# A fused sequence network on one core: wkv tail in its own PSUM bank beside the next row's levels, both routers picked together, each engine's steps in a table of its own

**Trace summary.** One profiled execution on the slowest core, in us unless ns is written; L12 is line 12 of the kernel. 1 busy time (PEld: TensorE's weight loads), 2 busy tenths in 40 slices (PEclk: granted clock), 3 DMA queues, 4 the chain that ended last, 5 costly groups with the idle time before them and its releaser, 6 DMA issues. The chain is left out here.

```text
span 1350.9 us, 23548 instructions
## 1 busy us (share of the span) xinstructions
PE 963.9 (71%) x7728; PEld 615.9 (46%) x7728; DVE 868.2 (64%) x2541; ACT 561.4 (42%) x1435; POOL 597.6 (44%) x468
## 2 busy tenths in 40 slices
PE   4677687868778687878777786877645499999800
PEld 1344344444345354444435354444422388888600
DVE  4536758585766858486776759585553377777556
ACT  1132433434243333434333332424232388888625
POOL 1113425345252725345261624435142256666676
PEclk8888988889797988879897888878665699999955
DMA  9900010101010110101010000101000123333166
GB/s 194 177 28 9 24 36 21 38 10 39 8 39 8 39 41 14 39 8 39 8 39 31 20 37 14 38 0 53 1 9 7 46 81 89 102 97 101 49 206 179
DMA packets 48460, 68.12 MB, mean 50 GB/s; under 512 B 6390, under 2 KB 31296, under 8 KB 48288
## 3 DMA queue, kind: packets, MB, share of 16 engines
q1 hardware_dynamic: 31776, 48.40, 14.4%
q0 software_dynamic: 8192, 14.97, 3.4%
q10 hardware_dynamic: 8448, 4.20, 1.0%
HBM read 31.49 MB, written 38.01 MB: 51 GB/s over the span
## 5 line engine op out<-in xcount | busy, mean ns | idle before, releaser
L493 POOL DMA_INDIRECT parts<-tile_out,tile_dest x128 | 136.7, 1068 | 96.0 <-issue 67.8
L1338 POOL DMA_INDIRECT slots_in<-x_rows,slot_scatter x128 | 130.0, 1016 | 48.1 <-issue 39.5
L1297 POOL TENSOR_TENSOR gn_rstd<-gn_var,powers 128x8 f32<-128x8 f32 x16 | 26.3, 1646 | 264.9 <-DVE gn_var L1143 264.9
L1116 DVE COPY_PREDICATED att<-mask,wkv_banks 128x512 f32<-128x512 uint32 x112 | 81.3, 726 | 95.4 <-PE wkv_banks L737 93.8
L1303 POOL TENSOR_TENSOR mixed<-mixed,x_in 128x512 f32<-128x512 f32 x80 | 91.8, 1162 | 92.3 <-DVE mixed L1076 92.3
L447 DVE TENSOR_TENSOR act_low<-act_h,act_high 128x512 fp32r<-128x512 f32 x128 | 85.3, 687 | 54.3 <-ACT act_high L397 54.3
L1297 POOL TENSOR_TENSOR rc<-rc_sq,powers 128x32 f32<-128x32 f32 x16 | 92.8, 5799 | 52.2 <-DVE rc_sq L1169 52.2
L737 PEld LDWEIGHTS wkv_banks<-recep,key 64*64 64x64 f32 x3072 | 57.5, 139 | 127.1 <-issue 126.0
L1297 POOL TENSOR_TENSOR ln_rstd<-ln_var,powers 128x4 f32<-128x4 f32 x48 | 48.3, 1007 | 150.2 <-DVE ln_var L1153 75.1
L737 PE MATMUL wkv_banks<-recep,key 64*64 64x64 f32 x3072 | 69.4, 229 | 62.3 <-DVE key L1106 38.5
L695 PE MATMUL mix<-lora,lora_bz 128*128 128x512 f32 x128 | 70.1, 632 | 12.1 <-ACT lora L873 12.1
(11 more groups left out here) (279 smaller groups left out, 2662.9 us busy)
## 6 DMA issues: line engine op xcount, KB each, us to landing
slots_in<-empty_slot SPq DMA_DIRECT2D x8, 1040.0 KB, 22.0
tile_in<-slots_in SPq DMA_DIRECT2D x32, 260.0 KB, 2.7
parts<-no_output SPq DMA_DIRECT2D x16, 512.0 KB
part_in<-parts SPq DMA_DIRECT2D x16, 512.0 KB, 4.8
expert_par<-experts SPq DMA_DIRECT2D x8, 514.5 KB, 4.0
x_in<-x_t SPq DMA_DIRECT2D x16, 256.0 KB, 2.6
x_res<-x_t SPq DMA_DIRECT2D x16, 256.0 KB, 2.8
out_dram<-y_out ACTq DMA_DIRECT2D x16, 256.0 KB, 2.8
```

The costliest lines, as they stand in the source:

```text
L493: nc.gpsimd.indirect_dma_start(parts, bass.IndirectOffsetOnAxis(ap=tile_dest[:, u, r:r + 1], axis=0), tile_out[:, b, r, :], None, bounds_c ...
L1116: v.copy_predicated(att[:, :, :, :], mask[:, step, :].unsqueeze(1).unsqueeze(1).to_broadcast([P, HEADS, SUB, 64]), by_head).then_inc(sem[" ...
L1297: return g.tensor_tensor(out, in_, powers[:, which, 0:n], ALU.pow)
L1338: g.indirect_dma_start(slots_in, bass.IndirectOffsetOnAxis(ap=slot_scatter[:, 2 * c + n:2 * c + n + 1], axis=0), x3_rows[:, n, c, :], None ...
```

**Timings so far.**

- median of 3 runs: 1360.89 us (1352.93 to 1373.31)
- the profiled execution: 1352.66 us
- its span, first to last instruction: 1350.9 us
- mean granted TensorE clock: 0.841
- busy PE / DVE / ACT / POOL: 963.9 / 868.2 / 561.4 / 597.6 us
- share of the span: 71% / 64% / 42% / 44%

**Computes.**

```python
# block 1, RWKV-6: x_last is x shifted by one token, dxa = x_last - x
lora_h = tanh((x + dxa*miu_x) @ A_lora)                  # five groups of 32
w,k,v,r,g inputs = x + dxa * (lambda_ + lora_h @ B_lora) # five mixes
k, v, r = k_in@Wk.T, v_in@Wv.T, r_in@Wr.T;  g = silu(g_in @ Wg.T)
w = td_miu + tanh(w_in @ td_A) @ td_B
# per head of 64: y_t = r_t @ (S + u*k_t^T v_t);  S = diag(exp(-exp(w_t))) S + k_t^T v_t
y = group_norm(y);  x = layernorm(x + (y*g) @ Wo.T)
# block 2: V = x@Wv.T + bv; scores s of 8 experts = LN(V@Wg.T+bg) + sigmoid(alpha)*LN(prototype norms)
topv, sel = top_k(s, 2); w = softmax(topv)
x = layernorm(x + V + sum_e w_e * (silu(V@W1[e].T + b1[e]) @ W2[e].T + b2[e]))
# block 3: minGRU; z = sigmoid(x@W_z+b_z), h~ = g(x@W_h+b_h); h_t = (1-z_t) h_{t-1} + z_t h~_t
x = layernorm(x + h)
# block 4: logits = x@Wr + br; top 2 of 8 experts, gates = softmax; each expert takes the first
# cap = N*2/8 tokens that chose it (rank by cumsum over all 8192 tokens); gelu MLP 128-512-128
x = layernorm(x + weighted expert outputs)
```

**Change tried.** PSUM: instead of two `gru` banks there are one `tail` bank and one `gru` bank. The tail of `wkv` uses `tail` alone for all that it had in `wkv0` and `wkv1` (intra products, y, transposes, product with `wo`, transposes). PE's first level waits for `state_ready` of the row before instead of `x1_ready`, and the intra products wait for `x1_ready`. The two `gru` products z and t go through one bank one after the other; the router columns are a product of their own after the norm's rows were read. The g gate is taken out of PSUM by ACT with a copy `lin_g`, and DVE makes `gate` a turn later from SBUF.

Routers: the two `top2_pick` calls become a fifth stage, `pick`, with one call per turn for `ffn` of row i-2 and `gru` of row i-3, both halves in tiles of 64 columns. Softmax of two becomes one Tanh of half the gap; the expert weights follow from `chosen` and `apart`. Ranks take four more short products instead of sums on DVE; slot arithmetic has fewer steps; the token index is added on POOL.

Order: the loop over step numbers is replaced by a table for each engine, whose entries are (stage, step, lag), read from first to last in each turn. A step may now stand in another turn: the tail's transposes and what follows have lag 2 (they had 1), delta and second norm of `ffn` lag 3 (2), scatter lag 4 (3). There are 20 turns instead of 19; turns 5 to 15 are the loop.

The diff, cut:

```diff
-        gru_banks = ctx.enter_context(nc.psum_tensor("gru_banks", [P, 2 * T], F32))
-                for n in ("mix0", "mix1", "ffn0", "ffn1")}
+                for n in ("mix0", "mix1", "ffn0", "ffn1", "tail", "gru")}
...
-        def pipeline(eng, stages, order=(ORDER, ORDER)):
-            def turn(i, live):
-                for step in range(STEPS):
-                    for lag in order[step > LEVELS]:
-                        if live[lag]:
-                            stages[lag](step - OFFSET[lag], i - lag)
...
+        T_SQ, T_VAR, T_ROWS, T_GATED, T_O, T_VAR1, T_X1 = 12, 13, 18, 19, 20, 21, 21
+        POOL_ORDER = (
+            (WKV, 21, 2), (MIX, 4, 0), (GRU, 16, 4), (GRU, 5, 3), (FFN, 2, 2), (MIX, 5, 0), (FFN, 5, 2),
...
+        def pipeline(eng, stages, order):
+            def turn(i):
+                for stage, step, lag in order:
+                    row = i - lag
+                    if not isinstance(i, int) or -(stage == PICK) <= row < B:
+                        stages[stage](step, row)
...
# PE
                 if step == 2:
-                    pe.wait_ge(sem["gate_ready"], j)
+                    pe.wait_ge(sem["g_read"], 2 * j)
...
                     if step == 0:
                         pe.wait_ge(sem["key_ready"], j + 1)
                         pe.wait_ge(sem["recep_ready"], 2 * j + 2)
-                        pe.wait_ge(sem["x1_ready"], j)
+                        pe.wait_ge(sem["state_ready"], j)
...
                     pe.wait_ge(sem["value_ready"], j + 1)
+                    pe.wait_ge(sem["x1_ready"], j)
...
             def gru(step, j):
                 if step == 0:
-                    pe.wait_ge(sem["normed_ready"], j)
-                    pe.wait_ge(sem["chosen_ready"], j)
                     pe.wait_ge(sem["x2_ready"], j + 1)
-                    mm(gru0[:, :], p("wz"), x2[:, :], start=True, stop=True).then_inc(sem["z_ps"], 1)
+                    pe.wait_ge(sem["slots_ready"], j)
+                    mm(gru_bank[:, :], p("wz"), x2[:, :], start=True, stop=True).then_inc(sem["z_ps"], 1)
                 if step == 1:
-                    pe.wait_ge(sem["slots_ready"], j)
-                    mm(gru1[:, :], p("wh"), x2[:, :], start=True, stop=True).then_inc(sem["t_ps"], 1)
+                    pe.wait_ge(sem["z_read"], j + 1)
+                    mm(gru_bank[:, :], p("wh"), x2[:, :], start=True, stop=True).then_inc(sem["t_ps"], 1)
...
+                if step == 6:
+                    pe.wait_ge(sem["normed_ready"], j + 1)
+                    columns(few, E1, gru_y, c_route[:, P:P + E1]).then_inc(sem["logits_ps"], 1)
                 if step == 9:
...
+                    pe.wait_ge(sem["chosen_ready"], j + 2)
+                    past(pe, sem["seen_ready"], j)
+                    picks = chosen[:, 1, :, :].rearrange("p c e -> p (c e)")
+                    mm(few, p("upper"), picks, start=True, stop=False)
+                    for c in range(1, SUB):
+                        mm(few[:, c * E1:], p("ones"), picks[:, 0:(SUB - c) * E1], start=False, stop=False)
+                    mm(few, p("ones"), seen[:, :].unsqueeze(1).to_broadcast([P, SUB, E1]),
                        start=False, stop=True).then_inc(sem["rank_ps"], 1)
...
# ACT
-                    f(tanh_g[:, :], mix0[:, :], ACT.Tanh, scale=0.5).then_inc(sem["tanh_g_ready"], 1)
+                    act.wait_ge(sem["gate_ready"], j)
+                    f(tanh_g[:, :], mix0[:, :], ACT.Tanh, scale=0.5).then_inc(sem["g_read"], 1)
+                    f(lin_g[:, :], mix0[:, :], ACT.Copy).then_inc(sem["g_read"], 1)
...
+            def pick(step, j):
+                if step == 1:
+                    act.wait_ge(sem["gap_ready"], j + 2)
...
+                    f(lead[:, half, :], gap[:, half, :], ACT.Tanh, scale=0.5).then_inc(sem["lead_ready"], 1)
...
# DVE
+            def pick(step, j):
+                if step == 0:
+                    link, _ = linker(sem["pick_step"], (j + 1) * PICK_STEPS)
...
+                    if half.start == 0:
+                        dve.wait_ge(sem["ffn_score_ready"], j + 2)
+                    if half.stop == 2:
+                        dve.wait_ge(sem["gru_score_ready"], j + 1)
...
+                    for n, src in ((0, flat(scores)), (1, flat(rest))):
+                        link(v.tensor_reduce(row(best[:, n, :, :]), src, AX_X, ALU.max))
...
+                        link(tt(flat(equal), src, row(best[:, n, :, :]).unsqueeze(2).to_broadcast(wide), ALU.is_equal))
+                        link(tt(flat(equal), flat(equal), desc, ALU.mult))
+                        link(v.tensor_reduce(row(place), flat(equal), AX_X, ALU.max))
+                        link(tt(flat(hot[:, n, :, :, :]), desc, row(place).unsqueeze(2).to_broadcast(wide), ALU.is_equal))
...
# POOL
+                if step == 10:
+                    pool.wait_ge(sem["scattered"], 16 * 2 * SUB * j)
+                    pool.wait_ge(sem["dest_ready"], 2 * j)
+                    g.tensor_tensor(x3_rows[:, :, :, P], dest[:, :, :], no_output[:, 0:2 * SUB].rearrange("p (n c) -> p n c", n=2), ALU.add).then_inc(sem["dest_ready"], 1)
```

More of the change, by code:

```diff
@@ L226, in build_network @@
         mix0, mix1 = bank["mix0"], bank["mix1"]
-        ffn0, ffn1 = bank["ffn0"], bank["ffn1"]
+        ffn0, ffn1, tail, gru_bank = bank["ffn0"], bank["ffn1"], bank["tail"], bank["gru"]
+        by_token = gru_bank[:, :].rearrange("p (c n) -> p c n", c=SUB)
+        few = gru_bank[:, 0:SUB * E1]
         sem = sems(
@@ new lines, in build_network, with picked @@
+        POOL_ORDER = (
+            (WKV, 21, 2), (MIX, 4, 0), (GRU, 16, 4), (GRU, 5, 3), (FFN, 2, 2), (MIX, 5, 0), (FFN, 5, 2),
+            (GRU, 10, 3), (MIX, 6, 0), (MIX, 7, 0), (MIX, 8, 0), (WKV, 13, 1), (FFN, 12, 2),
+        )
+        FILL = 5
+        def picked(j):
+            return slice(1, 2) if isinstance(j, int) and j == B - 1 else slice(0, 1) if isinstance(j, int) and j < 0 else slice(0, 2)
+        def pipeline(eng, stages, order):
[4 more added lines that the diff above has]
+                        stages[stage](step, row)
+            for i in range(FILL):
+                turn(i)
+            with eng.Fori(FILL, B) as i:
+                turn(i)
+            for i in range(B, B + FILL - 1):
+                turn(i)
@@ L631, in wkv @@
             def wkv(step, j):
-                if step == 1:
+                if step == 7:
                     sp.wait_ge(sem["o_ps"], j)
@@ L640, in gru @@
                 pass
-            pipeline(sp, (mix, wkv, ffn, gru))
+            pipeline(sp, (mix, wkv, ffn, gru), SP_ORDER)
             experts_sp(sp)
@@ L944, in ffn @@
                     f(half_h[:, n, :], ffn0[:, :], ACT.Identity, scale=0.5, bias=half_b1[:, n:n + 1]).then_inc(sem["h_read"], 1)
-                if step == 8:
-                    act.wait_ge(sem["ffn_gap_ready"], j + 1)
-                    f(ffn_top.ratio[:, :], ffn_top.gap[:, :], ACT.Exp).then_inc(sem["ffn_ratio_ready"], 1)
                 if step == 9:
@@ L1194, in ffn @@
-                if step == 8:
-                    link, _ = linker(sem["router_step"], j * ROUTER_STEPS + 22)
-                    dve.wait_ge(sem["ffn_ratio_ready"], j + 1)
-                    shares(link, ffn_top)
-                    for n in range(2):
-                        w = ffn_top.share[:, :, n:n + 1].to_broadcast([P, SUB, E0])
-                        link(tt(ffn_top.hot[:, n, :, :], ffn_top.hot[:, n, :, :], w, ALU.mult))
-                    part, _ = linker(sem["expert_w_ready"], 3 * j)
-                    part(tt(expert_w[:, :, :], ffn_top.hot[:, 0, :, :], ffn_top.hot[:, 1, :, :], ALU.add))
+                    past(dve, sem["chosen_ready"], j)
@@ L1270, in gru @@
                     dve.wait_ge(sem["rank_ps"], j + 1)
-                    rank = gru1[:, 0:SUB * E1].rearrange("p (c e) -> p c e", c=SUB)
-                    link(ts(over[:, :, :], rank, float(CAP), float(SLOTS), ALU.is_ge, ALU.mult))
-                    link(tt(slot_of[:, :, :], rank, p("slot_base").rearrange("p (c e) -> p c e", c=SUB), ALU.add))
-                    link(tt(slot_of[:, :, :], slot_of[:, :, :], over[:, :, :], ALU.max))
-                    for n in range(2):
-                        link(tt(pick_tmp[:, :, n, :], slot_of[:, :, :], gru_top.hot[:, n, :, :], ALU.mult))
+                    rank = few.rearrange("p (c e) -> p c e", c=SUB)
@@ L1282, in gru @@
-                    link(v.tensor_copy(x3_rows[:, :, :, P], dest[:, :, :]))
-                    link(ts(dest[:, :, :], dest[:, :, :], float(P * 2 * SUB), None, ALU.add))
-                    v.tensor_copy(x3_rows[:, :, :, P + 1], gru_top.share[:, :, :].rearrange("p c n -> p n c")).then_inc(sem["slots_ready"], 1)
-            pipeline(dve, (mix, wkv, ffn, gru))
+                    v.tensor_copy(slot_scatter[:, :], slot_f[:, :, :].rearrange("p n c -> p (n c)")).then_inc(sem["slots_ready"], 1)
+                if step == 12:
+                    dve.wait_ge(sem["lead_ready"], j + 2)
```

(8 more changed lines are left out.)

300 lines of the change are left out of this document (155 added, 145 removed).

**Effect.** Run time went down by 5.6%.

The changed kernel takes **1279.1 us** (median of 4 runs, 1273.26 to 1281.75); the kernel before took 1356.9 beside it (4 runs). The ratio is **0.9439, 95% interval 0.9372 to 0.9505**. The ratio sets the means of the fast runs against each other, which leaves out the 1373.31 us of the kernel before. The profiled execution is the slowest of the four, 1281.75 us with a span of 1280.0.

The account below looks back on a forecast made before the run. A chain bounds each 60.2 us turn: levels and states, then 20.9 without levels. 50.6 + 2.7 + 1.0 = 54.3 a turn; savings 77, 15 and 5 leave 1254 of span, 1263 scaled, forecast 1260, range 1195 to 1330.

Parts of the forecast that it names:

- The four stretches: One turn walked from first level to next: to level 3, to level 4, to last scaling, to next first level; 50.6 us.
- the two extra terms: Added to the walked turn of 50.6 us: 2.7 for POOL's adds beside the pick, 1.0 for PE's clock.
- The clock: PE products running at 1.2 GHz instead of 2.4: 1 us a turn taken, bounds 0 and 4.
- Stretch 1 has no gap: First level to end of level 3: PE has work throughout, 12.6 us, with FFN's delta at 3.4.
- Collisions: POOL's adds for v, r and g beside DVE's pick: 2.7 us a turn taken, 0.9 for each of three.
- The fill: Turns 1 and 2 have a shorter tail gap, 7.7 us less each: 15.
- the end: From turn 15's start to the last landing, 197.4 us before: 5 less, between 10 more and 15 less.
- Nothing collides: Rival: no collisions and the clock stays up, 50.6 us a turn, about 1215 in a run; chance 0.22.
- The power stalls the last scaling: Rival: POOL's 128x32 power blocks DVE's scaling up to 5.2 us; 59.5 a turn, 1331 in a run; chance 0.08.
- Not what it says: Rival: waiting for `x1_ready` before the intra products brings the gap back elsewhere; 60 us a turn, about 1338; chance 0.07.
- The scatter as gate: Rival: scatter issues delay ACT's `x_rows`, logits and joint pick; at 3.0 an issue 66.1 us a turn, 1418; chance 0.07.
- The clock falls further: Rival: all of stretch 4's products at 1.2 GHz, 8 us more instead of 1; 61.3 a turn, 1354; chance 0.06.

Follow-up runs that it names:

- experiment 1: Changed kernel with eight more dependent 128x64 DVE steps a turn in the pick, read by nobody: 1312.1 us (ratio 0.9722).
- experiment 3: Changed kernel with the tail and FFN delta put back at the end of their own turn in every engine's table: 1444.7 us (1.07).
- experiment 6: Kernel of experiment 5 with the FFN router brought forward in the tables of DVE, POOL, PE and ACT: 1220.4 us (0.9045).
- experiment 4: Changed kernel with four unread 128x512 products a turn on PE, two ahead of r, two behind v: 1260.7 us (0.9321).
- experiment 5: Changed kernel with POOL's k, v and r adds moved earlier and the scatter behind the last add, plus DVE's gate column step: 1263.4 us (0.9345).
- experiment 9: Changed kernel with unread 128x512 products on PE in the last turns alone (16 and 17): 1272.1 us (0.9387).
- experiment 2: Changed kernel with eight more dependent DVE steps a turn behind the tail's scaled rows, read by nobody: 1274.3 us (0.9439).
- experiment 8: Kernel of experiment 6 with the FFN's norm power moved ahead of the eight scatter issues in POOL's table: 1281.0 us (0.9439).

**Why the prediction came out right, point by point.**

**The mechanism was right.** The tail left the path, the turn went from 60.1 to 54.4 where 54.3 was forecast, and the router became what is late (experiments 1, 3 and 6). The time is 19 us above the 1260 and inside the range.

**The four stretches** of the turn shown: 15.3 us (510.71 to 526.02) where 12.6 was forecast, 6.5 (6.6), 11.4 (11.5), 21.8 (19.9 and the 2.7 and 1.0 of the two extra terms, 23.6). The last level of the first stretch is that at 525.33, of the second 531.79, and the third ends with the scaling at 543.46. By the means of the twelve turns levels and states take 37.4 (37.4), from there to the pick 7.5 (4.8 and 2.7), the pick 3.1 (3.1), from it to the next first level 6.4 (5.3 and 1.0).

- *The clock, mis-sized and misplaced.* "Stretch 1 has no gap" made me price the delta at the upper level. PE had waited for the add, the pick and the expert weights shortly before, and the delta took 6.4 us (511.77 to 518.18) instead of 3.4. With g's 2.08 instead of 1.0 the term is 4 in this turn, the upper bound given, not 1. In the other two of three the delta takes 4.6, so over the loop it is some 2.8. Experiment 4 gives 1.5 of it back. That levels and states were hit all the same is luck of errors that cancel: key transposes with intra products took 2.6 (544.16 to 546.73) instead of 3.7.
- *Collisions, right in size, off in place.* 0.79 + 0.82 + 0.93 = 2.5 a turn against 2.7 taken (short steps reckoned at 0.19, as in experiment 5). They hit the norm and one long step, not the pick, whose twelve steps took 3.1 as forecast.
- *PE's busy time*, forecast at 44 a turn, is 45.6 (546.76 / 12), with part of the products at the lower level.
- *The fill* gave 10.5 instead of 15. In experiment 9, with the same streams there, turns 0 to 2 took 103.9 us at a clock of 0.96 instead of 111.4 at 0.90, so one trace does not tell whether the 15 was wrong.

**The step that failed is the end:** "the tail and the delta of the last row only change places ... 5 less". With turn 15's own gain that meant 10.9 less; it was 9.8 more, which is 20.7 of the 26 us by which the span's forecast was short. Reckoned as there, without that gain, it is 15.7 more, outside the bounds given (10 more to 15 less). From turn 15's `dx` on, before and after: to the last row's first level 63.8 and 55.7; from there to the delta of the row ahead of it 37.9 and **55.7**; to the last row's delta 49.6 and 45.5; to the last ranks 30.7 and 34.2; to the load 15.4 and 16.2. The 17.8 in the second stretch are the step: before, that row's router lay beside the levels, and its delta followed the last state by 3.9 us (963.27 - 959.41). Now the delta waits for a router that starts behind the states and follows them by 14.2 (894.23 - 880.05), 10.3 more; the other 7.5 lie in the levels. Last state on DVE and delta on PE before:

```profile
958.21 1.20 DVE L1135 SCALAR_TENSOR_TENSOR state<-state,total,wkv_banks 64x64 f32<-64x64 f32 x4
963.27 2.07 PE L830 MATMUL ffn<-x,folded 128*128 128x512 f32 x2 [1.02 <-DVE hid L1217]
```

and after:

```profile
838.50 1.13 PE L757 MATMUL wkv_banks<-recep_u,key 64*64 64x64 f32 x32
...
878.85 1.20 DVE L1155 SCALAR_TENSOR_TENSOR state<-state,total,wkv_banks 64x64 f32<-64x64 f32 x4
...
888.06 0.64 PE L885 MATMUL gru<-chosen,par 128*128 128x32 f32 x2 [7.02 <-DVE chosen L1319]
...
894.23 2.08 PE L852 MATMUL ffn<-x,folded 128*128 128x512 f32 x2 [1.02 <-DVE hid L1230]
```

I had counted the router's 13.2 us in every full turn and left it out of the turn that has no `mix`. In experiment 2 the same stretch is 49.6: the delta again 14.2 behind the last state, the levels up to their half-level products 28.8 us at a clock of 0.89 instead of 35.2 at 0.70. So some 12 of the 17.8 stay when the clock is higher; this rests on reading traces, no run took the order alone away there.

**The rivals.** *Nothing collides*: 2.5 us do. *The power stalls the last scaling*: 0.47 inside a power of 5.47. The Trainium skill ("SBUF — State Buffer", section "SBUF: two separate sides") lets a VectorE instruction with two SBUF inputs and a GpSimd instruction that reads SBUF block one another for an instruction's whole length; the trace agrees for adds (1.01 against 0.19 with the add moved), and not for the powers (0.47, and 0.19 at 551.58). In turn 16 of the same trace, where no add runs, the three stretched steps take 0.19, 0.19 and 0.68. *Not what it says*: x1 was read out of PSUM about 11 us ahead of the intra products, as in the walk. *The scatter as gate*: the issues end before `x_rows` needs them. But experiment 8 shows the mechanism beside it, eight issues that hold up POOL's next entry; it decides if they start some 7 us later. *The clock falls further*: the loop's clock is 0.90; before it was 0.87 over the same twelve turns, and the 0.83 of the prediction is one turn's.

**What to carry to other kernels.**

- A serial tail laid beside the next row gains only as much as the next chain leaves, here 5.7 of some 11.6 us a turn (by the one order tried): look at once at what now stands last (the router) and move that too, which gave 4.4 more with the adds.
- The same padding in two places tells in two runs what is on the path; and in-order queues want the whole table read, the entry behind the moved one first.
- A pipeline's drain is not a loop turn minus something: walk its turns one by one.
- A wait read from one turn is not the loop's: 1.95 us stood in one turn of three, 0.9 is the mean (experiment 8). Take means over the loop before pricing a change.
